# Layer-norm statistics from two bn_stats over interleaved row pairs, with no aggregation, in a four-layer graph network kernel

### What does this kernel compute?

```python
def _layernorm(x, axis=-1, eps=1e-05):
    m = jnp.mean(x, axis=axis, keepdims=True)
    v = jnp.var(x, axis=axis, keepdims=True)
    return (x - m) / jnp.sqrt(v + eps)
...
    x = _layernorm(x + _L0_gnn_ref(...))  # message MLP, segment mean, node MLP
    x = _layernorm(x + _L1_gnn_ref(...))  # degree-scaled neighbour sum, one matmul
    x = _layernorm(x + _L2_gnn_ref(...))  # two GRU layers with typed edges
    x = _layernorm(x + _L3_gnn_ref(...))  # two sorted-neighbour convolutions with batch norm
    return x
```

### What was edited?

One bn_stats reads two rows at once, element by element in turn: the pattern `p (r d) -> p d r` steps from row 0 to row 1 (512 bytes on) and back to the next element. The instruction keeps separate statistics of the even and the odd elements, so its six outputs are count, mean and count times variance of each row. Two such instructions serve a group, each over 256 elements. The bn_aggr are gone from every layer norm; epsilon is added together with a multiplication by 1/128, in one instruction on VectorE in every phase (in the dense GRU it moves there from GpSimd). The helper, and the last dense phase as an example of all nine places:

```diff
+        def row_stats(st, rows):
+
+            for j in range(0, J, 2):
+                last = nc.vector.bn_stats(st[:, j:j + 2, :].rearrange("p r s -> p (r s)"),
+                                          rows[:, j * D:(j + 2) * D].rearrange("p (r d) -> p d r", r=2))
+            return last
...
                     def stats(g):
                         u = g % 4
                         after(dve, sum_d, g)
-                        after(dve, mv_d, g - 4)
-                        for j in range(J):
-                            last = nc.vector.bn_stats(st[u][:, j, :], SUM[u][:, spans[j]])
-                        last.then_inc(st_d, 1)
-
-                    def moments(g):
+                        after(dve, shift_d, g - 4)
+                        row_stats(st[u], SUM[u][:, :]).then_inc(st_d, 1)
+
+                    def eps(g):
                         u = g % 4
                         after(dve, st_d, g)
-                        after(dve, shift_d, g - 4)
-                        for j in range(J):
-                            last = nc.vector.bn_aggr(mv[u][:, j, :], st[u][:, j, :])
-                        last.then_inc(mv_d, 1)
-
-                    def eps(g):
-                        u = g % 4
-                        after(dve, mv_d, g)
                         after(dve, rstd_d, g - 4)
-                        nc.vector.tensor_scalar(ve[u][:, :, 0], mv[u][:, :, 1], EPS, None, ADD).then_inc(eps_d, 1)
+                        nc.vector.tensor_scalar(ve[u][:, :, 0], st[u][:, :, 2], 1.0 / D, EPS, MUL, ADD).then_inc(eps_d, 1)
 
                     def shift(g):
                         u = g % 4
                         after(dve, rstd_d, g)
                         after(dve, out_d, g - 4)
-                        nc.vector.scalar_tensor_tensor(sh[u][:, :, 0], mv[u][:, :, 0], -1.0, rs[u][:, :, 0], MUL, MUL).then_inc(shift_d, 1)
+                        nc.vector.scalar_tensor_tensor(sh[u][:, :, 0], st[u][:, :, 1], -1.0, rs[u][:, :, 0], MUL, MUL).then_inc(shift_d, 1)
 
                     for k in range(NG + 4):
                         staged(k - 2, NG, stats)
                         staged(k, NG, scale)
-                        staged(k - 2, NG, moments)
                         staged(k - 3, NG, shift)
                         staged(k - 2, NG, eps)
```

In the dense GRU:

```diff
-            def rstd_steps(self, pool, i, shift=False):
...
-                    last = nc.gpsimd.tensor_scalar(self.ve[u][:, :, 0], self.mv[u][:, :, 1], EPS, None, ADD)
...
+                    nc.vector.tensor_scalar(self.ve[u][:, :, 0], self.st[u][:, :, 2], 1.0 / D, EPS, MUL, ADD).then_inc(self.eps, 1)
```

More of the change, by code:

```diff
@@ L264, in build @@
         norm_bufs = [[[sb(f"{n}_{k}{u}", [P, J, w]) for u in range(2)] for n, w in
-                      (("stats", 6), ("moments", 2), ("vareps", 1), ("rstd", 1), ("shift", 1))] for k in range(2)]
+                      (("stats", 3), ("vareps", 1), ("rstd", 1), ("shift", 1))] for k in range(2)]
         islot = [sb(f"islot{u}", [P, 4, J], I32) for u in range(2)]
@@ L279, in build @@
         hotrow = [sb(f"hotrow{k}", [P, 2, GR]) for k in range(2)]
-        mvq = [sb(f"mvq{q}", [P, 4 * J]) for q in range(2)]
+        stq = [sb(f"stq{q}", [P, 6 * J]) for q in range(2)]
         veq, rsq, shq = ([sb(f"{n}{q}", [P, 2 * J]) for q in range(2)] for n in ("veq", "rsq", "shq"))
@@ L906, in stats1 @@
                     after(dve, r1d, g)
-                    after(dve, mvd, g - 2)
-                    for j in range(J):
-                        last = nc.vector.bn_stats(st1[g % 2][:, j, :], r1[g % 2][:, j, :])
-                    last.then_inc(st1d, 1)
-                def moments(g):
-                    after(dve, st1d, g)
-                    after(dve, shd, g - 2)
-                    for j in range(J):
-                        last = nc.vector.bn_aggr(moment(g % 2)[:, j, :], st1[g % 2][:, j, :])
-                    last.then_inc(mvd, 1)
-                def eps(g):
-                    after(dve, mvd, g)
+                    after(dve, shd, g - 2)
+                    row_stats(st1[g % 2], flat(r1[g % 2])).then_inc(st1d, 1)
+                def eps(g):
+                    after(dve, st1d, g)
                     after(dve, powd, g - 2)
-                    nc.vector.tensor_scalar(veq[g % 2][:, 0:J], moment(g % 2)[:, :, 1], EPS, None, ADD).then_inc(epsd, 1)
+                    nc.vector.tensor_scalar(veq[g % 2][:, 0:J], st1[g % 2][:, :, 2], 1.0 / D, EPS, MUL, ADD).then_inc(epsd, 1)
                 def elu(g):
@@ L1088, in __init__, with stats_steps, rstd_steps @@
                 self.r, self.y = r, y
-                self.stats, self.moments, self.eps, self.rstd, self.shift, self.done = ph.sems(6)
+                self.stats, self.eps, self.rstd, self.done = ph.sems(4)
                 self.ago = 1
[L1091 to L1099, removed]
+                self.st, self.ve, self.rs, _ = norm_bufs[bufs]
+            def stats_steps(self, dve, i, rdone):
                 for u in range(2):
                     dve.wait_ge(rdone, ready(i, u))
[L1102 to L1105, removed]
+                    free(dve, self.done, i, ago=self.ago, u=u)
+                    row_stats(self.st[u], flat(self.r[u])).then_inc(self.stats, 1)
                 for u in range(2):
                     dve.wait_ge(self.stats, ready(i, u))
[L1108 to L1112, removed]
-            def rstd_steps(self, pool, i, shift=False):
-                for u in range(2):
-                    pool.wait_ge(self.moments, ready(i, u))
-                    pool.sem_inc(gate, 1)
-                    last = nc.gpsimd.tensor_scalar(self.ve[u][:, :, 0], self.mv[u][:, :, 1], EPS, None, ADD)
-                    if shift:
-                        last = nc.gpsimd.tensor_scalar(self.sh[u][:, :, 0], self.mv[u][:, :, 0], -1.0, None, MUL)
-                    last.then_inc(self.eps, 1)
+                    free(dve, self.rstd, i, ago=self.ago, u=u)
+                    nc.vector.tensor_scalar(self.ve[u][:, :, 0], self.st[u][:, :, 2], 1.0 / D, EPS, MUL, ADD).then_inc(self.eps, 1)
+            def rstd_steps(self, pool, i):
                 for u in range(2):
@@ L1136, in scale_steps @@
                     for j in range(J):
[L1137 to L1146, removed]
+                        last = nc.vector.tensor_scalar(self.y[u][:, j, :], self.r[u][:, j, :], self.st[u][:, j, 1:2], self.rs[u][:, j, :], SUB, MUL)
                     last.then_inc(self.done, 1)
@@ L1441, in body @@
                         late(i, q, L2, n_pairs, lambda i, q: cell1.q_steps(dve, i, (0,)))
-                        late(i, q, L6, n_pairs, lambda i, q: norm.moments_steps(dve, i, rd))
+                        late(i, q, L6, n_pairs, lambda i, q: norm.stats_steps(dve, i, rd))
                         late(i, q, L2, n_pairs, lambda i, q: cell1.q_steps(dve, i, (1,)))
@@ L1470, in edge_layer @@
             rows = yN
-            st, mv, ve, rs, sh = norm_bufs[0]
+            st, ve, rs, sh = norm_bufs[0]
             TA, TD, PJ, MS, G_R, G_Z, G_H, G_I = PS
@@ L1804, in residual, with stats, eps @@
                         nc.vector.tensor_tensor(flat(rN[u]), PJ[:, :], flat(xd[u]), ADD).then_inc(sum_d, 1)
-                    def row_stats(g):
+                    def stats(g):
                         u = g % 2
                         after(dve, sum_d, g)
-                        for j in range(J):
-                            last = nc.vector.bn_stats(st[u][:, j, :], rN[u][:, j, :])
-                        last.then_inc(st_d, 1)
-                    def moments(g):
+                        after(dve, shift_d, g - 2)
+                        row_stats(st[u], flat(rN[u])).then_inc(st_d, 1)
+                    def eps(g):
                         u = g % 2
                         after(dve, st_d, g)
-                        after(dve, shift_d, g - 2)
-                        for j in range(J):
-                            last = nc.vector.bn_aggr(mv[u][:, j, :], st[u][:, j, :])
-                        last.then_inc(mv_d, 1)
-                    def eps(g):
-                        u = g % 2
-                        after(dve, mv_d, g)
                         after(dve, rstd_d, g - 2)
-                        nc.vector.tensor_scalar(ve[u][:, :, 0], mv[u][:, :, 1], EPS, None, ADD).then_inc(eps_d, 1)
+                        nc.vector.tensor_scalar(ve[u][:, :, 0], st[u][:, :, 2], 1.0 / D, EPS, MUL, ADD).then_inc(eps_d, 1)
                     def shift(g):
@@ L1885, in first_edges @@
             r1, x1, x2 = rN, yN, zN
-            (st1, mv1, _, _, sh1), (st2, mv2, _, _, sh2) = norm_bufs
+            (st1, _, _, sh1), (st2, _, _, sh2) = norm_bufs
             biased = [hotrow[u][:, 0, :] for u in range(2)]
@@ L2149, in stats1, with eps1, eps2 @@
                         after(dve, sum1_d, g)
-                        for j in range(J):
-                            last = nc.vector.bn_stats(st1[g % 2][:, j, :], r1[g % 2][:, j, :])
-                        last.then_inc(st1_d, 1)
```

(67 more changed lines are left out.)

51 lines of the change are left out of this document (17 added, 34 removed).

### Where does the old version spend its time?

How to read it: one execution, slowest core, us unless ns; L and a number is a source line. 1 busy time by engine, 2 the same in 40 slices (tenths; PEclk the granted TensorE clock), 3 DMA queues, 4 the chain that set the end, 5 groups by cost and what they waited for, 6 DMA issues and landing times. The chain is left out here.

```text
span 4355.3 us, 59893 instructions
## 1 busy us (share of the span) xinstructions
PE 3485.5 (80%) x14981; PEld 2182.1 (50%) x14981; DVE 3379.4 (78%) x10735; ACT 2372.6 (54%) x4868; POOL 2918.5 (67%) x2639
## 2 busy tenths in 40 slices
PE   5688888837775666599979999999699779687984
PEld 3466666614443556444435555555344368564331
DVE  6888888847876888665547888888688779797985
ACT  2498888813443677432337777777133346222752
POOL 1378888757773788677737888888577644362547
PEclk9999999969998888799989999999899889898997
DMA  3244444433332666444433434443344279684873
GB/s 87 87 146 146 138 137 142 138 93 102 104 104 68 203 209 205 142 124 146 139 114 104 134 127 130 132 134 115 103 126 133 94 218 273 150 196 134 280 238 117
DMA packets 463650, 621.83 MB, mean 143 GB/s; under 512 B 71541, under 2 KB 220204, under 8 KB 463308
## 3 DMA queue, kind: packets, MB, share of 16 engines
q1 hardware_dynamic: 402700, 534.09, 39.0%
q0 software_dynamic: 54912, 83.37, 8.8%
q10 hardware_dynamic: 5696, 0.55, 0.1%
HBM read 402.95 MB, written 218.46 MB: 143 GB/s over the span
## 5 line engine op out<-in xcount | busy, mean ns | idle before, releaser
L1196 PE MATMUL ps<-big,Whh 128*128 128x512 f32 x1176 | 538.0, 594 | 0.4 <-ACT big L1401 0.4
L1616 PE MATMUL ps<-big,We 128*128 128x512 f32 x800 | 355.6, 598 | 8.3 <-DVE big L1766 4.1
L1196 PEld LDWEIGHTS ps<-big,Whh 128*128 128x128 f32 x1176 | 213.3, 191 | 214.6 <-issue 211.8
L1229 POOL TENSOR_TENSOR big<-big 128x512 f32<-128x512 f32 x196 | 247.9, 1284 | 70.9 <-ACT big L1223 70.9
L605 POOL DMA_INDIRECT me<-node_tab,ix x208 | 238.7, 1147 | 70.8 <-issue 48.5
L612 POOL DMA_INDIRECT meta<-me,rank_ix x208 | 224.2, 1078 | 63.1 <-issue 60.9
L1766 DVE SCALAR_TENSOR_TENSOR big<-r2N,zN 128x512 f32<-128x512 f32 x400 | 253.9, 686 | 9.7 <-ACT zN L1677 5.6
L1214 DVE SCALAR_TENSOR_TENSOR big<-ps,bhh,hid 128x512 f32<-128x512 f32 x196 | 146.5, 747 | 141.3 <-ACT hid L1207 137.5
L1616 PEld LDWEIGHTS ps<-big,We 128*128 128x128 f32 x800 | 150.8, 191 | 195.1 <-issue 189.0
L689 PE MATMUL ps<-big,hotrow 128*128 128x256 f32 x832 | 201.7, 398 | 21.5 <-ACT hotrow L747 11.4
L1239 POOL TENSOR_TENSOR big<-big 128x512 f32<-128x512 f32 x98 | 141.5, 1464 | 109.1 <-DVE big L1234 109.1
(11 more groups left out here) (437 smaller groups left out, 10960.7 us busy)
## 6 DMA issues: line engine op xcount, KB each, us to landing
xN<-x_tab SPq DMA_DIRECT2D x196, 256.0 KB, 3.3
h_tab<-yN SPq DMA_DIRECT2D x124, 256.0 KB, 2.3
krow<-key_row SPq DMA_DIRECT2D x100, 256.5 KB, 4.2
agg<-in_xt SPq DMA_DIRECT2D x98, 256.0 KB, 3.4
big<-x_tab SPq DMA_DIRECT2D x98, 256.0 KB, 3.1
x_tab<-hid SPq DMA_DIRECT2D x98, 256.0 KB, 3.5
agg<-x_tab SPq DMA_DIRECT2D x98, 256.0 KB, 2.8
x_tab<-zN SPq DMA_DIRECT2D x98, 256.0 KB, 2.0
```

Source lines behind the costliest of these rows:

```text
L1196: last = nc.tensor.matmul(bank[:, :], Whh[:, l, c * D:(c + 1) * D], h, start=True, stop=not both)
L1229: nc.gpsimd.tensor_tensor(self.d[u], h[u], self.n[u], SUB).then_inc(self.dd, 1)
L1616: last = nc.tensor.matmul(MS[:, :], We[:, l * NTYPE + t, :], masked[g % 2][:, t, :], start=(t == 0), stop=(t == NTYPE - 1))
```

### How long did it take before?

| | |
|---|---|
| measured, median of three | 4357.0 us |
| span of the profiled execution | 4355.3 us |
| busy: TensorE / VectorE / ScalarE / GpSimd | 3485.5 / 3379.4 / 2372.6 / 2918.5 us |

### What was predicted before the run?

It took TensorE to hold the GRU phases, GpSimd's issues the ranking and first edge layer, VectorE the last dense phase; gains of 20 + 13 + 7 + 3 = 43 us gave 4314 us, 4275 to 4352 us in 8 of 10 cases.

### What happened to the run time?

Change in run time: -1.6%.

The changed kernel takes 4291.0 us (median of four runs, 4285.0 to 4295.5) against 4358.8 us (also four runs) for the kernel before on the same chip: a ratio of 0.984 (95% interval 0.9825 to 0.9858), 68 us less. The forecast was 4314 us, 4275 to 4352 us.

A forecast was written before the change was run, and what follows sets the result against it.

The forecast's parts named there:

- the two finishing phases: Last dense phase and last edge phase: forecast to give 20 us and 3 us.
- A bn_stats over an interleaved pair costs about 0.42 us: Layer norms: one bn_stats over 256 elements takes about 0.42 us, or 0.36 us overlapping, if interleaved reads run one element a cycle.
- The strongest rival: Interleaved read at two cycles an element: 0.69 us an instruction, group 1.3 against 1.26 us, about 4370 us; chance of slower 0.08.
- 0.5 us of VectorE time less a group, 260 us in all: Layer norms: a group of four rows falls from 0.89 + 0.37 us to about 0.75 us, for 517 groups.
- The second layer can give only GpSimd's 13 us of waiting: Second layer: GpSimd busy 89.64 of 109 us, waiting for VectorE 12.9 of 327 us; about 13 us can be won.
- The first edge layer gives nothing, since GpSimd's indirect issues fill its time: First edge layer: GpSimd's indirect issues fill its time; forecast difference 0 us.
- The first dense layer gives 7 us, all at its start: First dense layer: its start may give 7 us; with the ranking, GpSimd's indirect issues fill the time.
- The GRU phases stay, held by TensorE: The two GRU phases: TensorE busy 107 to 108 of 109 us, forecast difference 0 us.
- The last edge phase gives 3 us: Last edge phase: may give 3 us.
- The last dense phase stops at 1.68 us a group, by DMA or ScalarE, and gives 20 us: Last dense phase: VectorE holds it at 1.88 us a group; floor 1.68 us with DMA share 0.87, ScalarE 86.96 us; 20 us.

### Why was the prediction right in direction and size, and where its steps missed?

The main cause of the 68 us (4358.8 to 4291.0 us) is that VectorE's work for the layer norms held up four phases by a little, through its instruction time and through a chain of instructions each waiting for the one before, and the change took both down until something else set the pace. In the second layer (25.2 us less) GpSimd no longer waits for VectorE's statistics, 5.2 us where it was 20.0. In the last dense phase (15.1 us less) VectorE had set the pace itself, and TensorE does now. In the first edge layer (12.8 us less) and the first dense layer (12.7 us less) GpSimd's indirect issues became shorter with less work on VectorE beside them; how VectorE lengthens them was not tested. The last edge GRU fell by 5.4 us, within what a phase varies. The pairing alone, with all aggregations kept, brought the kernel to 4321.0 us, and the aggregations' removal alone, with one bn_stats a row, to 4305.2 us: 36 and 54 us against the runs of the kernel before beside them, 90 together, where both gave 68. They overlap because each phase gives only what lies above its next limit.

The forecast was a gain of 43 us, two thirds of what was measured. The terms for the second layer, the first edge layer and the first dense layer were too small and those for the two finishing phases too large, so a part of the misses cancels in the sum.

- **A bn_stats over an interleaved pair costs about 0.42 us.** Right: 420 ns from SBUF, 423 ns from PSUM. The strongest rival, two cycles an element and 0.69 us an instruction, fell with it. The Trainium skill, on the page "SBUF — State Buffer", section "Door 1: The DMA port swizzle", has 16-byte lines and a penalty for each access that crosses to a new one. By it the alternation over 512 bytes would have been slow; VectorE shows no such penalty here, and the measurement decides for this instruction.
- **0.5 us of VectorE time less a group, 260 us in all.** The prices of the instructions held: in the last dense phase the rows of the four bn_stats and four bn_aggr came to 87.2 + 36.3 us for 98 groups, those of the two new bn_stats to 74.8 us, 0.50 us a group less. VectorE as a whole was relieved of less. Its busy time fell by 44.6 us for the 98 groups of the first dense layer and by 35.8 us for the 98 of the last, 0.46 and 0.37 us a group. In all it fell from 3379.4 to 3277.7 us, since it rose by 59.5 us in the dense GRU (673.1 to 732.6 us). The step had taken the rows of two kinds of instruction by themselves, while they overlap with others beside them, and it had put the added work in the dense GRU at nothing.
- **The second layer can give only GpSimd's 13 us of waiting.** The mechanism was right: it ended at GpSimd's pace, one step each 14.4 us where it was about 15.35. There GpSimd's waits are nearly gone and its gathers stand close to the shortest of them (940 ns). The size was not right. The whole phase held 20.0 us of waits for VectorE, not only the 12.9 us of the stretch that was read, and they fell to 5.2 us; and GpSimd's own gathers, which the step took as fixed, became shorter, 100 of them from 107.5 to 98.2 us. With four idle aggregations a group added back the phase still took 381.3 us, with one bn_stats a row 378.5 us, and with VectorE's full old work but no dependence between bn_stats and aggregation 380.5 us, against 402.5 us. Any small relief of VectorE's chain was enough.
- **The first edge layer gives nothing, since GpSimd's indirect issues fill its time.** This failed. The reading was right, before and after: 300 issues follow one another with never more than 0.32 us between them. But the phase gave 12.8 us, since neither the issues nor what follows them is fixed. The 300 issues fell from 336.1 to 330.2 us and the stretch behind the last of them from 62.3 to 55.3 us. One issue takes 944 ns at the least and up to 2152 ns; a row of gathers that stands at 1348 ns each before stands at 984 ns after, while others of the same kind rose from 1066 to 1352 ns. With the statistics over half of each row the issues took 322.3 us and the phase another 9.4 us less; with four idle aggregations a group put back behind epsilon, 337.1 us and the phase 490.1 us, as before. So a GpSimd whose busy time and issue gaps add up to the phase isn't shown to be out of VectorE's reach.
- **The first dense layer gives 7 us, all at its start.** Low, 12.7 us, and not all at its start. The first indirect issue of the ranking starts 144.7 us into the phase before and 140.1 us after, so 4.6 us came ahead of it. The other 8 us came in the ranked part, where GpSimd had been read as full: its 416 indirect issues fell from 462.9 to 455.1 us. With aggregations that nobody reads put back ahead of epsilon they took 463.0 us and the phase 852.7 us, 7.7 us more. That is little above what a phase varies between executions, but the five kernels that execute aggregations all lie at 852.7 to 860.4 us and the three that don't at 845.0 to 848.6 us.
- **The GRU phases stay, held by TensorE.** Right for the dense one, +1.2 us; the last edge GRU gave 5.4 us, which a single execution can't tell from nothing.
- **The last edge phase gives 3 us.** It gave 0.6 us, which is as good as nothing.
- **The last dense phase stops at 1.68 us a group, by DMA or ScalarE, and gives 20 us.** The size was near: 1.72 us and 15.1 us. The engine was wrong: the waits for a DMA add up to 0.8 us in 150 us of the phase. TensorE sends two f32 products of 512 columns through it for each group, 0.86 us each without a pause, at a granted clock of 1.00 of full speed (2.4 GHz), and no such product follows faster anywhere in the trace. With the statistics over half of each row TensorE was still busy 29.8 to 30.0 of 30 us and the phase took 183.8 us. The profile before had TensorE at 109 of 109 us too, and the step passed it over for the two engines with visible reserve. That row alone would not have settled it, as the ends of matmuls are modelled: before, the products stood 0.92 and 0.97 us apart and the row still said 109. The 0.86 us came from the distance of their starts.

What the dependence alone was worth: the kernel with the old VectorE instructions but nothing waiting for an aggregation took 33.6 us less than before outside the dense GRU, 22.0 of them in the second layer. Where an aggregation stood right behind its bn_stats, the link cost VectorE 0.12 us (the aggregation starts 0.04 us behind the end of bn_stats instead of 0.08 us ahead of it). With the pairs in place the same waiting was worth 9 us only (4321.0 against 4311.8 us; one kernel adds epsilon on GpSimd and the other on VectorE in the dense GRU, and the ranges of the two overlap, so this figure is not clean). What time and waiting are each worth can't be given as two numbers, since either alone takes the second layer to GpSimd's pace. Why the indirect issues become shorter was not tried.

### What carries over to other kernels?

When an engine leads by a few per cent, price a change by the distance to the next engine's step, not by the instruction time removed: two halves of a change can each bring most of it. To find that next step, look for an engine whose instructions start at the shortest distance that the trace has for their kind, and don't take the busy time of GpSimd's indirect issues as fixed: it changed here with VectorE's work (336.1 to 322.3 us for the same 300 issues). A result that VectorE's next instruction uses cost a gap of 0.12 us here, so put independent work between the two, or drop the link.

### What did the runs show of the hardware?

bn_stats keeps the even and the odd elements apart, so that an interleaving access pattern gives the separate statistics of two rows in one instruction, and reading SBUF or PSUM with 512 bytes between neighbours cost nothing (420 and 423 ns for 256 elements, where 128 and 512 neighbouring ones took 285 and 698 ns).

Moving the addition of epsilon to VectorE in the dense GRU was not free for VectorE. Four elements a partition took 732 ns there on average, against 164 ns in the last dense phase; the groups of the kernel after:

```profile
L1095 DVE TENSOR_SCALAR vareps<-stats 128x4 f32<-128x4 f32 x98 | 67.6, 732 | 0.0
...
L3029 DVE TENSOR_SCALAR vareps<-stats 128x4 f32<-128x4 f32 x98 | 16.1, 164 | 0.0
```

The timeline of VectorE in that phase:

```profile
2601.64 1.18 DVE L1095 TENSOR_SCALAR vareps<-stats 128x4 f32<-128x4 f32 x2
```

and of GpSimd:

```profile
2600.24 2.48 POOL L1191 TENSOR_TENSOR big<-big 128x512 f32<-128x512 f32 x2
2602.68 2.50 POOL L1273 TENSOR_TENSOR xb<-agg,bo_bc 128x512 f32<-128x512 f32 x2
```

VectorE's two small additions lie under GpSimd's tensor_tensor and end (2602.82 us) just behind it (2602.72 us). The average hides two kinds: 57 of the 98 additions took over 400 ns, and each of them ended within 0.2 us of the end of a GpSimd instruction; the other 41 took 0.16 to 0.26 us. VectorE's scaling instructions in that phase went from 460 to 567 ns on average. The Trainium skill, page "SBUF — State Buffer", section "Who interferes with whom", has VectorE and GpSimd share a pair of SBUF ports, which one of them holds for a whole instruction while the other blocks, and counts tensor_scalar among the instructions that can take it. The trace agrees, with 732 against 164 ns. The phase didn't lengthen by it here (838.3 us against 837.1); TensorE is busy 788.3 us of it. With VectorE's old load added as well it took 890.1 us, 53 us more than before; how much of that is this blocking was not taken apart.
